# One head-weighting path for two attention layers: the values become the stationary operand in the second layer too, and the order of the engines' work changes

**Profile.** One profiled execution on the slowest core, in us unless ns is written; L12 is line 12 of the kernel. 1 busy time (PEld: TensorE's weight loads), 2 busy tenths in 40 slices (PEclk: granted clock), 3 DMA queues, 4 the chain that ended last, 5 costly groups with the idle time before them and its releaser, 6 DMA issues.

```text
span 1719.5 us, 51658 instructions
## 1 busy us (share of the span) xinstructions
PE 1584.1 (92%) x16425; PEld 1349.7 (78%) x16426; DVE 1213.1 (71%) x3980; ACT 1071.8 (62%) x2693; POOL 1185.6 (69%) x1715
## 2 busy tenths in 40 slices
PE   6899999958998999999999999999999999999996
PEld 4666666637996788888888888888888888889885
DVE  3778777744554577777777777777777777777785
ACT  3777777724555566666666666666666666666654
POOL 3556566532555577778877788777888778787785
PEclk9999999958999999999999999999999999999998
DMA  2322222235542000000000000000000000000000
GB/s 79 100 74 79 76 73 77 85 91 133 145 123 65 20 11 17 14 20 14 17 17 14 20 14 17 17 13 21 14 17 17 14 20 14 17 17 11 5 8 10
DMA packets 92102, 68.96 MB, mean 40 GB/s; under 512 B 13936, under 2 KB 87696, under 8 KB 91920
## 3 DMA queue, kind: packets, MB, share of 16 engines
q1 hardware_dynamic: 76512, 49.34, 9.8%
q0 software_dynamic: 5120, 12.62, 2.4%
q10 hardware_dynamic: 10288, 4.74, 1.1%
HBM read 35.74 MB, written 22.52 MB: 34 GB/s over the span
## 4 chain that ended last, share of the span: by engine, by line
PE 52%; DVE 19%; issue 10%; another core or an unknown queue 4%; DMA 4%; ACT 4%; POOL 3%; SPq 3%; DVEq 1%; ACTq 0%; POOLq 0%
PE s_bank L1919 7%; PE s_bank L1920 6%; PE s_bank L1921 6%; PE tb L1717 6%; DVE halves L1490 5%; PE s_bank L1854 4%; PE po L1866 4%; PE po L1750 4%; DMA kx<-kT 3%; DVE qkv L1479 3%; PE s_bank L1697 3%; SPq L410 2%; PE s_bank L2069 2%; POOL qkv L729 1%
## 5 line engine op out<-in xcount | busy, mean ns | idle before, releaser
L729 POOL TENSOR_TENSOR qkv<-qkv,scaled 128x384 f32<-128x384 f32 x480 | 494.6, 1030 | 169.8 <-ACT scaled L1017 139.6
L1017 ACT ACTIVATE scaled<-s_bank,wg 128x384 f32<-128x384 f32 x449 | 257.6, 583 | 129.0 <-PE s_bank L1921 127.4
L1919 PE MATMUL s_bank<-proj_hi,hn_hi 128*128 128x384 f32 x900 | 331.5, 368 | 1.3 <-DVE qkv L1479 1.2
L1479 DVE SCALAR_TENSOR_TENSOR qkv<-s_bank,wg,qkv 128x384 f32<-128x384 f32 x449 | 274.6, 612 | 60.5 <-PE s_bank L1921 47.4
L1920 PE MATMUL s_bank<-proj_lo,hn_hi 128*128 128x384 f32 x900 | 303.8, 338 | 0.0
L1921 PE MATMUL s_bank<-proj_hi,hn_lo 128*128 128x384 f32 x900 | 302.3, 336 | 0.0
L1717 PE MATMUL tb<-ident,prob 128*128 128x128 f32 x1024 | 162.8, 280 | 22.1 <-issue 10.3
L1919 PEld LDWEIGHTS s_bank<-proj_hi,hn_hi 128*128 128x128 f32 x900 | 169.4, 188 | 17.0 <-ACT scaled L1017 5.9
L1920 PEld LDWEIGHTS s_bank<-proj_lo,hn_hi 128*128 128x128 f32 x900 | 170.0, 189 | 3.0
L1921 PEld LDWEIGHTS s_bank<-proj_hi,hn_lo 128*128 128x128 f32 x900 | 169.2, 188 | 0.0
L1717 PEld LDWEIGHTS tb<-ident,prob 128*128 128x128 f32 x1024 | 118.2, 142 | 54.3 <-issue 42.9
(11 more groups left out here) (296 smaller groups left out, 3859.6 us busy)
## 6 DMA issues: line engine op xcount, KB each, us to landing
xs<-sorted_in SPq DMA_DIRECT2D x71, 128.5 KB, 2.2
kx<-kT SPq DMA_DIRECT2D x256, 32.0 KB
sorted_out<-yo SPq DMA_DIRECT2D x71, 64.0 KB, 1.6
xin<-in_x SPq DMA_DIRECT2D x32, 128.0 KB, 2.1
cin<-in_ctx SPq DMA_DIRECT2D x32, 128.0 KB, 2.3
ctx_cols<-xcT SPq DMA_DIRECT2D x32, 128.0 KB, 1.7
w<-in_L_ffn_W SPq DMA_DIRECT2D x16, 256.0 KB, 3.8
xcT<-ctx_cols SPq DMA_DIRECT2D x32, 128.0 KB, 2.5
```

The lines of the kernel that those rows point to most:

```text
L729: g.tensor_tensor(into, into, scaled[m % SCALED][:, 0:cols], ALU.add).then_inc(dense_added, 1)
L1017: ins = act.activation(into, bank[:, 0:3 * D], ACT.Copy, scale=wg[v % 4][:, 1, k:k + 1])
L1479: v.scalar_tensor_tensor(out=acc, in0=bank[:, 0:3 * D], scalar=wg[w % 4][:, 0, k:k + 1], in1=acc, op0=ALU.mult, op1=ALU.add).then_inc(dens ...
L1919: pe.matmul(bank[:, 0:cols], hi[:, tile], of(proj_hi), start=True, stop=False)
```

**Timings so far.**

| | before |
|---|---|
| time, median of 3 runs | 1714.47 us (1713.13 to 1716.31) |
| profiled execution: its time / its span | 1721.22 us / 1719.5 us |
| TensorE matmul busy | 1584.1 us (92%) |
| TensorE weight load busy | 1349.7 us (78%) |
| VectorE busy | 1213.1 us (71%) |
| ScalarE busy | 1071.8 us (62%) |
| GpSimd busy | 1185.6 us (69%) |
| chain that ended last | TensorE 52%, VectorE 19%, issue 10%, DMA 4%, ScalarE 4%, GpSimd 3%, SyncE's queue 3% |
| mean granted TensorE clock | 0.977 of full speed |

**Task.**

```python
# attention of a layer, cut
scores = einsum('bqhd,bkhd->bhqk', q, k) * scale
attn   = softmax(where(mask, scores, NEG_INF), axis=-1)
out    = einsum('bhqk,bkhd->bqhd', attn, v).reshape(b, s, d) @ Wo + bo
# feed-forward, first layer: each token goes to one of 8 experts (argmax of x @ Wr + br),
#   y = gelu(x @ W1[e] + b1[e]) @ W2[e] + b2[e], times that expert's probability
# feed-forward, second layer: 16 soft experts with weights w (softmax over active gates)
q, k, v = (einsum('ne,neh->nh', w, einsum('nc,ech->neh', x, p)) for p in (q_proj, k_proj, v_proj))
o   = softmax(q @ k.T / sqrt(128)) @ v          # per sequence of 64
out = einsum('enh,ehc->nc', einsum('ne,nh->enh', w, o), o_proj)
```

**Patch.** In the second layer the values become the stationary operand, in one group of 32 matmuls for each unit instead of four groups of eight; the result is turned, inverted, divided and turned back on VectorE, as in the first layer. `upper_heads` on TensorE and `copy_oT` on ScalarE go away. The values' projection and the small attention's scores of the second layer are computed in tiles of 32 stationary columns instead of 64. VectorE's sequences of dependent steps are cut into functions of one step each, and other steps are put between some of them. Bodies of all engines are in a new order. In the first layer two of the four key DMAs are issued by ScalarE.

```diff
-LOWER_MAXIMA = (0, 1, 3, 2)
-LOWER_SUBTRACTED = (0, 1, 2, 3)
+LOWER_MAXIMA = (1, 2, 0, 3)
+LOWER_SUBTRACTED = (1, 0, 2, 3)
...
@@ SyncE, place_keys
-                for r in range(4):
+                for r in range(2 if layer == 0 else 4):
                     sp.dma_start(kx[r:P:4, r, :], kT[r:P:4, :]).then_inc(q["keys_placed"], 16)
@@ ScalarE
+            def place_keys(v, r):
+                q = s[0]
+                if exists(v):
+                    act.wait_ge(q["k_ready"], v + 1)
+                    act.dma_start(kx[r:P:4, r, :], kT[r:P:4, :]).then_inc(q["keys_placed"], 16)
...
-            def copy_oT(q, u):
-                if exists(u):
-                    act.wait_ge(q["oT_in_psum"], u + 1)
-                    wait(act, q["y_in_psum"], u)
-                    act.activation(oT[:, :, :], m0[:, 0:256].rearrange("p (t n) -> p t n", t=2), ACT.Copy)\
-                        .then_inc(q["oT_ready"], 1)
...
             def body0(u, par):
                 q = s[0]
-                copy_turned(q, u, 3)
+                copy_v(q, u + 1, 1 - par)
+                small_exp(u - 2)
+                copy_pT(q, u, 1)
+                copy_pT(q, u, 2)
+                copy_xcT(u + 2, par)
+                exp_quad(q, u + 1, 1)
+                copy_pT(q, u, 3)
+                keys(0, u + 2)
+                apply_second_norm(0, u - 1, ...)
+                place_keys(u + 2, 2)
                 exp_quad(q, u + 1, 0)
-                apply_second_norm(0, u - 1, ...)
-                exp_quad(q, u + 1, 1)
+                place_keys(u + 2, 3)
                 queries(0, u + 2)
-                keys(0, u + 2)
                 copy_x1T(u - 1)
                 exp_quad(q, u + 1, 2)
-                copy_turned(q, u + 1, 0)
+                copy_pT(q, u + 1, 0)
                 exp_quad(q, u + 1, 3)
-                copy_v(q, u + 2, par)
-                copy_turned(q, u + 1, 1)
-                copy_turned(q, u + 1, 2)
-                small_exp(u - 1)
-                copy_xcT(u + 3, 1 - par)
@@ VectorE, second layer
             def normalise(q, u):
-                if exists(u):
-                    v.wait_ge(q["pv_in_psum"], 4 * u + 4)
-                    step = Steps(v, q["vec_rden"], u, 1)
-                    o = po[:, 0:2 * HEADS * VW].rearrange("p (a c) -> p a c", c=VW)
-                    step(v.reciprocal(rden[:, :], o[:, :, HD]))
-                    wait(v, q["oT_in_psum"], u)
-                    v.tensor_tensor(on[:, :, :].rearrange("p t (h d) -> p (t h) d", d=HD), o[:, :, 0:HD],
-                                    bcast(rden[:, :], HD, 2), ALU.mult).then_inc(q["heads_ready"], 1)
+                turn_heads(q, u)
+                invert_sums(q, u)
+                divide_heads(q, u)
+                return_heads(q, u)
@@ TensorE
-            def weigh_turned(u, par):
+            def weigh_values(q, u, par):
                 if exists(u):
-                    q = s[0]
                     pe.wait_ge(q["probT_ready"], 4 * u + 4)
...
-            def weigh_values(q, u, par, j):
-                if exists(u):
...
-                            ins = pe.matmul(po[64 * half:64 * half + 64, col:col + 2 * VW],
-                                            pT[j % 2][:, t, r, 64 * half:64 * half + 64],
-                                            vb[par][:, seq, 2 * j + r, :, :].rearrange("p h c -> p (h c)"),
-                                            start=True, stop=True, skip_group_check=True)
...
-            def upper_heads(v):
-                if exists(v):
-                    since((v + 1, s[1]["v_ready"], v + 2), (v - 1, f["gate_logits"], v))
-                    pe.wait_ge(s[1]["heads_ready"], v + 1)
-                    for t in range(2):
-                        ins = pe.transpose(m0[:, P * t:P * t + P], on[:, t, :], ident[:, :])
-                    ins.then_inc(s[1]["oT_in_psum"], 1)
@@ TensorE, body of the second layer, around the weighting
                 upper_probs(u + 2, 2)
-                tokens_parts(u, 0, 6, 7)
-                upper_values(u + 3)
-                upper_weigh(u + 2, 0)
-                token_scores(u - 1)
-                upper_weigh(u + 2, 1)
...
-                upper_weigh(u + 2, 2)
-                upper_weigh(u + 2, 3)
...
+                upper_probs(u + 2, 3)
+                tokens_parts(u, 0, 12)
                 tokens_parts(u, 1, 10)
-                upper_heads(u + 2)
-                token_weights(u - 1)
-                tokens_parts(u, 0, 12)
+                upper_values(u + 3)
+                upper_weigh(u + 2)
                 tokens_parts(u, 1, 11)
```

More of the change, by code:

```diff
@@ L56, in free, with wait @@
         ins.then_inc(self.sem, 1)
-    def wait(self):
-        self.eng.wait_ge(self.sem, self.unit * self.per_unit + self.n)
+    def wait(self, n=None):
+        self.eng.wait_ge(self.sem, self.unit * self.per_unit + (self.n if n is None else n))
     def __call__(self, ins):
@@ L329, in upper_units @@
         def upper_units(eng, body):
-            for u in range(UNITS + 2):
+            for u in range(UNITS + 3):
                 body(u)
@@ L340, in part_no, with wait_used, wait_used_before @@
             return parts_until(u) + (k if kind == "q" else E1 * exists(u) + k)
+        def wait_used(eng, t, u, kind, k):
+            if t == 1:
+                eng.wait_ge(dense_used[1], part_no(u, kind, k) + 1)
+            elif kind == "q":
+                eng.wait_ge(dense_used[0], E1 * u + k + 1)
+            else:
+                eng.wait_ge(f["row_sums"], E1 * (u - 1) + 4 * k + 4)
+        def wait_used_before(eng, t, u):
+            if exists(u - 2):
+                wait_used(eng, t, u - 1, "o", 3)
+            else:
+                wait_used(eng, t, u - 1, "q", E1 - 1)
         def added_no(u, kind, k):
@@ L731, in body1 @@
             def body1(u):
[L732 to L735, removed]
+                add(u, "q", 1)
+                hidden_length(u + 1)
+                gather(u + 4)
+                add(u, "q", 2, 3)
+                if u == 0:
+                    residual(1, 3, 1)
+                if u > 0:
+                    pad_row(u + 3)
+                lower_hidden(u + 1)
+                add(u, "q", 4, 5, 6, 7, 8, 9, 10)
+                lower_heads(u - 1)
+                add(u, "q", 11, 12, 13)
                 if exists(u + 4):
                     norm(1, u + 4)
[L738 to L744, removed]
+                add(u, "q", 14, 15)
+                add(u, "o", 1)
                 hidden_norm(u + 2)
[L746 to L749, removed]
+                add(u, "o", 2)
+                if exists(u + 4):
+                    residual(1, u + 4, u % 2)
+                add(u, "o", 3)
             pad_row(0)
@@ L831, in copy_v @@
                     act.wait_ge(q["v_in_psum"], v + 1)
-                    wait(act, q["pv_in_psum"], v - 1 if q is s[0] else 4 * v - 4)
+                    wait(act, q["pv_in_psum"], v - 1)
                     for half in range(2):
@@ L1009, in take_part @@
                     if kind == "o" and k == 0:
-                        wait(act, f["res_ready"], u - 1)
+                        wait(act, f["sum_steps"], 2 * (u - 1))
                     act.wait_ge(dense_filled[1], part_no(u, kind, k) + 1)
@@ L1150, in similarity, with stats_rows, stats_join, first_rows @@
                 step(v.tensor_tensor(simn[:, :], simm[:, :], simn[:, :], ALU.mult))
[L1152 to L1155, removed]
+            def stats_rows(sm, x, six):
+                for t in range(2):
+                    v.bn_stats(six[:, t, :], x[:, t, 0:D]).then_inc(sm, 1)
+            def stats_join(sm, u, six, two):
+                v.wait_ge(sm, 4 * u + 2)
                 apart(v)
                 for t in range(2):
-                    step.free(v.bn_aggr(two[:, t, :], six[:, t, :]))
-                step.end()
-            def first_stats(layer, w, par):
+                    v.bn_aggr(two[:, t, :], six[:, t, :]).then_inc(sm, 1)
+            def first_rows(layer, w, par):
                 q = s[layer]
@@ L1166, in first_stats, with first_join, second_rows, second_join @@
                     apart(v)
-                    stats(q["vec_ln"], w, xin[par], st6, mv)
-            def second_stats(layer, u, x):
-                q = s[layer]
[L1171 to L1176, removed]
+                    stats_rows(q["vec_ln"], xin[par], st6)
+            def first_join(layer, w):
+                if exists(w):
+                    stats_join(s[layer]["vec_ln"], w, st6, mv)
+            def second_rows(layer, u, x):
+                q = s[layer]
+                if exists(u):
+                    v.wait_ge(q["x_mid_ready"], u + 1)
+                    wait(v, q["xn2_ready"], u)
+                    if layer == 1:
+                        wait(v, f["nrm_ready"], u)
+                    apart(v)
+                    stats_rows(q["vec_ln2"], x, st6b)
+            def second_join(layer, u):
+                if exists(u):
```

(86 more changed lines are left out.)

365 lines of the change are left out of this document (187 added, 178 removed).

**After the run.** Run time went down by 2.6%.

| | before | after |
|---|---|---|
| time, median of 8 runs | 1713.28 us (1711.59 to 1716.31) | 1668.17 us (1666.08 to 1671.35) |
| ratio, 95% interval | | 0.9737 (0.9726 to 0.9748) |
| span of the profiled execution | 1719.5 us | 1671.0 us |
| mean granted TensorE clock | 0.977 | 0.963 |

The account below looks back on a forecast made before the run. The prediction took TensorE in the second layer as the bound. From 1714.5 us it subtracted 52 us for the second layer and 3 us for the first, giving 1660 us, range 1628 to 1688, with a 0.90 chance of faster.

Parts of the forecast that it names:

- 52 us won by the new form: Second layer: 58 us saved on TensorE over 32 units, less a tenth of the gain for waits left behind.
- Work taken from TensorE in the second layer comes off the time nearly in full.: Second layer: TensorE, busy 927.72 of 960 us, decides; other engines have 20% or more free.
- the rival that the prediction named: Second layer: turns between VectorE's parts keep TensorE's banks full 2.3 us a unit, 16 us lost, 1730 us; slower: 0.07.
- The form saves 1.45 us a unit and the transposes 0.38, 58 us, less a tenth.: Second layer: weighting falls from 2.55 to 1.1 us a unit, transposes of 0.38 go; together 1.8 us a unit.
- VectorE rises to some 82%, still below TensorE.: Second layer: turning there and back adds about 1.1 us a unit to VectorE, from 723.64 of 960 us.
- The first layer gains 3 us, within 12 either way.: First layer: TensorE busy 36.22 of 40 us, key-DMA wait 5.3 us in 200; new order wins few tenths a unit.

**Why the time fell by 45 us, and what the prediction had right and wrong.**

**The main cause.** In these traces, where GpSimd runs a pair of indirect DMAs (the scatter of a unit's tokens in the first layer, the gather in the second) while TensorE runs a group of small-tile matmuls (fewer than 128 stationary rows or columns), the engines that wait for that group, and for what follows it, are released only 0.3 to 1.2 us after the second indirect DMA ends. Before, the second layer's gather hit the scores in every unit looked at: they were seen 1.75 us late, and TensorE ran dry behind them. As part of its new order the change moves the gather from the end of GpSimd's body in the second layer to its beginning, where TensorE works on full-width projections, which signal after 0.014 us under it. That one move, made alone in the kernel before, took it from 1714.66 us to 1671.64 us (0.9733), and shortened the second layer from 1178.9 to 1137.4 us. On top of it the values as the stationary operand took the second layer to 1099.1 us, another 38.3 us. Against that stands the first layer, where the new order lets the scatter run into the weighting: its signal comes 2.72 us late, and TensorE then waits 1.75 us a unit. With the first layer put back into its old order the kernel took 1628.56 us, 0.9533 of before instead of 0.9737, so the new order there costs 35 us. The sum 1713.3 - 41.5 - 38.3 + 35 gives 1668.5; measured were 1668.17. That is closer than its terms are known: the stage times are of single executions, which differ by some 7 us.

**The predicted time, 1660 us within 1628 to 1688, held; the sum behind it did not.** It had two terms, 52 us won by the new form (the values as the stationary operand) in the second layer and 3 us by the first layer's order. A gain of 41.5 us was missing, the 52 came to 38.3, and the 3 us won were 35 us lost. That these three errors nearly cancel, to 8 us, is luck.

- *"Work taken from TensorE in the second layer comes off the time nearly in full."* True only where TensorE waits for nothing. In the old order it didn't hold: the new form alone, in the kernel before, took 1721.14 us, 1.0063 of before. Its weighting fell to 1.09 us a unit, but TensorE waited 20.5 us in 12 units for banks that VectorE had not emptied, 1.7 us a unit. That is the rival that the prediction named, full banks for 2.3 us a unit and 1730 us. There the scores were no longer held up (the wait for their maxima fell from 12.9 us in 400 to 0.2), so a free gather alone does not make the form pay either. In the new order TensorE waits 2.6 us in 400 for the banks, and the form does win. Which part of the new order frees them, no run shows.
- *"The form saves 1.45 us a unit and the transposes 0.38, 58 us, less a tenth."* The mechanism was right, the size too large: 38.3 us for 52. The old weighting was put at 28.0 / 11 = 2.55 us a unit; but its 736 records are 11.5 units, so 2.43. And busy time counts the end of each small group while the next matmul already runs. From the first record of a group to that of the next other matmul, the old weighting takes 2.08 us a unit before and 2.00 in one group in the new order, the new one 1.01, and the transposes 0.22 and 0.14. That makes 1.13 to 1.29 us a unit, 36 to 41 us in 32 units.
- *"VectorE rises to some 82%, still below TensorE."* It rose to 824.63 of 920 us, 90%, and stayed below TensorE's 99%.
- *The second layer's order was given no term.* It was worth 41.5 us. The trace of before had the rows: in 700 to 1100 us VectorE waited 33.5 us in 11 units for "remote" (no record ends at the moment of release) before the maxima, and TensorE 12.9 us for VectorE behind it. A release by "remote" on one core, with the matmuls recorded as done, should have been looked up in the timeline, where the gather stands over it.
- *"The first layer gains 3 us, within 12 either way."* This step failed. It lost 35 us. Only the key DMAs were weighed there. TensorE's wait for them did go, 5.3 us in 200 to nothing, and it stayed away with all four back on SyncE in the kernel after; that run was 11 us slower (0.9804 against 0.9737), and TensorE waited 2.0 instead of 1.75 us a unit for the same late signals. What was not weighed is what GpSimd does while TensorE weighs. Holding only the scatters back behind TensorE's transposes, in the kernel after, took it to 1645.16 us in one execution, 0.962 of before. That is some 20 of the 35 us. The other 15 are not settled: in that run the late signal falls on the values' projection, VectorE waits 36.8 us in 200 for the later scatters and TensorE 12.5 us for ScalarE.

**What stays open.** The traces show when the consumers are released, and in one kernel the matmuls' own records stand still: with the first layer back in its old order the values' projection stops between two of its matmuls for 0.6 to 0.85 us in 18 of 20 units, until 0.60 to 0.74 us after the second scatter's end. Whether that is so wherever the signal is late, and what TensorE shares with GpSimd's indirect DMA, no run here shows.

**What to carry to other kernels.**

When a wait is released by "remote" on a kernel of one core, look at what GpSimd does in that moment: here a group of small-tile matmuls under an indirect DMA shows as done 1.1 to 2.9 us before its consumers are let go. Try gathers and scatters under full-width matmuls, or hold them back until the small group's signal is out; here an added wait made the kernel faster, 1645.16 us against 1668.17. Read the gain off the kernel, not off the wait: with the new form alone the scores were free and the time stayed. And price a new order of one engine by what it newly overlaps with on the others, not only by the work that it moves.

**What the runs showed of the hardware that was not expected.**

- TensorE's release of small-tile groups during an indirect DMA: 44 ns without one (weighting, first layer of before), 2.72 us with one (after, in all 16 units looked at, 100 to 300 us). ScalarE and VectorE signal in time in the same moments, 9 and 11 ns after their instructions' ends. The Trainium skill, "TensorE: Matmul & The Clock Gate", Part 3 (The cost: per-tile semaphore tail), fits the tail of packed matmuls as 25 ns + 4.7 ns for each tile + 26.3 ns for each increment, and gives 126 ns as measured for 16 tiles with one increment. The weighting has one increment for its 32 matmuls; the trace is under the page's 126 ns without an indirect DMA and far over it with one, so the measurement decides, and the page's formula has no term for it.
- The stall cost clock too. Over 100 to 300 us the granted clock was 1.00 before and 0.92 after, where TensorE had stood 1.75 us in every unit: nine times in these 200 us it fell to the lower of its two levels, 1.2 GHz. With the scatters held back it was 1.00 again. One record of the scores took 496 ns in after and 381 ns with the scatters held. The Trainium skill, "TensorE: Matmul & The Clock Gate", Part 1 (A second HAM failure mode: psum-queue depth-cycling), tells of a kernel in which frequent short idle times between groups of matmuls made the clock swing between its two levels; the trace agrees in that the clock swung in the run with the gaps (0.92) and held in those without (1.00).
- Busy time by line overstates small groups: the same 32 matmuls with the weights stationary are busy for 2.43 us a unit in four groups between other work (before) and 2.07 us in one group, at 211 and 212 ns a record. From a group's first record to the next other matmul it is 2.08 and 2.00 us.
